# Two graph attention layers on one core: turns, value products and fills in other slots

### What does this kernel compute?

```python
h = maximum(layernorm(x), 0)
# layer 0, per head
q, k, v = h @ Wq, h @ Wk, h @ Wv
p0 = softmax(where(adj, q @ k.T * 64**-0.5, -3.4e38))
x = x + (p0 @ v) @ Wo + bo
h = maximum(layernorm(x), 0)
# layer 1, per head
m = h @ map_w.T + map_b
n = m / norm(m)
cos_adj = (n @ n.T) * ~mask > 0.1
p1 = softmax(where(mask, -1e10, (m @ q_w.T + q_b) @ (m @ k_w.T + k_b).T / 32**0.5)) * keep
a = cos_adj * p1
x = x + relu((a @ (h @ gcn_w.T + gcn_b)) @ gcn_W.T / (a.sum(-1) + 1))
```

### What does the change do?

Turns move from five to six slots behind their unit, and value products from seven to eight slots behind their step, which ends them in the second slot of a step (pattern position 1) instead of the first (position 0). The short bodies at the start keep the old distances. The ring of probability buffers has eight places instead of seven. Every fill and side step of the full bodies has a new slot.

```diff
--- before.py
+++ after.py
@@ -27,34 +27,38 @@
 N_SLOTS = STEPS * len(PATTERN)
 
 HEAD_SLOTS = {-2: 12, -1: 2 * STEPS, 0: 34}
-PROB_RING = 7
+PROB_RING = 8
 TURN_RING = 9
 WORK_BANKS = 2
 SCORE_BANKS = 4
 
-LAG_COS, LAG_SELECT, LAG_TURN, LAG_PV = 2, 2, 5, 7
+LAG_COS, LAG_SELECT = 2, 2
+
+
+LAG_TURN, LAG_PV = 6, 8
+HEAD_LAG_TURN, HEAD_LAG_PV = 5, 7
 
 
 FILLS = (
-    ("k0", 1, 1, 1), ("v0", 1, 0, 6), ("out_proj", 0, 1, 7), ("v0", 1, 1, 8), ("finish", -2, 1, 9),
-    ("h1_turn", 0, 0, 10), ("h1_turn", 0, 1, 11), ("mv", 0, 0, 14), ("mv", 0, 1, 15), ("mv", 0, 2, 17), ("mv", 0, 3, 19),
-    ("q1", 0, 0, 21), ("k1", 0, 0, 23), ("n_turn", 0, 0, 26), ("q1", 0, 1, 27), ("k1", 0, 1, 29), ("finish", -1, 0, 32),
-    ("h0_turn", 2, 0, 33), ("h0_turn", 2, 1, 34), ("q0", 2, 0, 37), ("k0", 2, 0, 39), ("n_turn", 0, 1, 40),
-    ("out_proj", 1, 0, 44), ("q0", 2, 1, 46),
+    ("k0", 1, 1, 3), ("out_proj", 0, 1, 8), ("v0", 1, 0, 9), ("v0", 1, 1, 10), ("finish", -2, 1, 11),
+    ("h1_turn", 0, 0, 12), ("h1_turn", 0, 1, 12), ("mv", 0, 0, 15), ("mv", 0, 1, 16), ("mv", 0, 2, 17), ("mv", 0, 3, 18),
+    ("q1", 0, 0, 21), ("k1", 0, 0, 23), ("n_turn", 0, 0, 24), ("q1", 0, 1, 27), ("k1", 0, 1, 30), ("finish", -1, 0, 33),
+    ("h0_turn", 2, 0, 34), ("h0_turn", 2, 1, 35), ("q0", 2, 0, 39), ("k0", 2, 0, 40), ("n_turn", 0, 1, 41),
+    ("out_proj", 1, 0, 45), ("q0", 2, 1, 46),
 )
 
 
 STEPS_AT = (
     ("mask1", -1, 3, 1), ("mask0", 1, 3, 1),
     ("factors", -2, 1, 3),
-    ("ln1_stats", 0, 1, 7), ("ln1_apply", 0, 1, 7),
-    ("m_square", 0, 0, 14), ("m_square", 0, 1, 15), ("m_sums", 0, 0, 16), ("m_norms", 0, 0, 16), ("n_scale", 0, 0, 17),
-    ("m_square", 0, 2, 18), ("m_square", 0, 3, 20), ("m_sums", 0, 1, 21), ("m_norms", 0, 1, 21), ("n_scale", 0, 1, 22),
-    ("ln0_stats", 2, 0, 26), ("ln0_apply", 2, 0, 26), ("ln0_stats", 2, 1, 28), ("ln0_apply", 2, 1, 28),
+    ("ln1_stats", 0, 1, 8), ("ln1_apply", 0, 1, 8),
+    ("m_square", 0, 0, 15), ("m_square", 0, 1, 16), ("m_sums", 0, 0, 17), ("m_norms", 0, 0, 17), ("n_scale", 0, 0, 18),
+    ("m_square", 0, 2, 18), ("m_square", 0, 3, 19), ("m_sums", 0, 1, 20), ("m_norms", 0, 1, 20), ("n_scale", 0, 1, 21),
+    ("ln0_stats", 2, 0, 25), ("ln0_apply", 2, 0, 25), ("ln0_stats", 2, 1, 26), ("ln0_apply", 2, 1, 26),
     ("factors", -1, 0, 27),
-    ("mask0", 2, 0, 27), ("mask1", 0, 0, 31), ("add_bo", 1, 0, 32), ("mask0", 2, 1, 35), ("mask1", 0, 1, 36),
-    ("q1_parts", 0, 1, 38), ("k1_parts", 0, 1, 39),
-    ("mask0", 2, 2, 42), ("mask1", 0, 2, 45),
+    ("mask0", 2, 0, 30), ("mask1", 0, 0, 31), ("add_bo", 1, 0, 32), ("mask0", 2, 1, 36),
+    ("q1_parts", 0, 1, 37), ("k1_parts", 0, 1, 38), ("mask1", 0, 1, 39),
+    ("mask0", 2, 2, 42), ("mask1", 0, 2, 43),
     ("ln1_stats", 1, 0, 45), ("ln1_apply", 1, 0, 45),
 )
 
@@ -124,7 +128,7 @@
         for k in self.bodies:
             self.first[k] = total
             total += HEAD_SLOTS.get(k, N_SLOTS)
-        self.units, self.unit_at, self.of = [], [None] * total, {}
+        self.units, self.unit_at, self.turn_at, self.of = [], [None] * total, [None] * total, {}
         self.fills = [[] for _ in range(total)]
         self.steps = [[] for _ in range(total)]
         counts = {"X": 0, "Y": 0}
@@ -142,6 +146,7 @@
                     counts[kind] += 1
                     self.units.append(u)
                     self.unit_at[self.slot(k, s)] = u
+                    self.turn_at[self.slot(k, s) + (HEAD_LAG_TURN if k in HEAD_SLOTS else LAG_TURN)] = u
                     self.of[kind, g, step, j] = u
                     ended[k, step] = self.slot(k, s)
 
@@ -159,7 +164,7 @@
                         self.steps[self.slot(k, s)].append((task, k + ahead, part))
             for step in range(STEPS):
                 if (k, step) in ended:
-                    self.fills[ended[k, step] + LAG_PV].append(("pv", k, step))
+                    self.fills[ended[k, step] + (HEAD_LAG_PV if k in HEAD_SLOTS else LAG_PV)].append(("pv", k, step))
 
         self.by_bank = [t for here in self.fills for t in here]
         early = [(task, g, part) for here in HEAD_FILLS.values() for task, g, part, _ in here if task in SPLIT_BY_DVE]
@@ -621,9 +626,8 @@
                 u = plan.lagged(a, LAG_COS)
                 if u and u.kind == "Y":
                     cosines(u)
-                u = plan.lagged(a, LAG_TURN)
-                if u:
-                    turn_weights(u)
+                if plan.turn_at[a]:
+                    turn_weights(plan.turn_at[a])
                 for key in plan.fills[a]:
                     fill(key)
 
@@ -833,8 +837,8 @@
                     nc.scalar.activation(dst[0], raw, ACT.Identity).then_inc(split_high, 1)
 
             for k, s, a in plan.walk():
-                if plan.lagged(a, LAG_TURN):
-                    copy_turned(plan.lagged(a, LAG_TURN))
+                if plan.turn_at[a]:
+                    copy_turned(plan.turn_at[a])
                 if plan.unit_at[a]:
                     exp(plan.unit_at[a])
                 for key in plan.fills[a]:
```

### Where does the old version spend its time?

The page is one execution under the profiler, slowest core; times in us unless marked ns, Lnnn a source line. Parts: engine busy times, 40 slices in busy tenths (PEclk is TensorE's granted clock), DMA queues, the critical chain, the costliest instruction groups (busy, mean ns, idle before and its releaser), DMA issues.

```text
span 1567.5 us, 42645 instructions
## 1 busy us (share of the span) xinstructions
PE 1478.9 (94%) x15148; PEld 1131.9 (72%) x15148; DVE 1083.2 (69%) x3412; ACT 1135.1 (72%) x2696; POOL 891.9 (57%) x1192
## 2 busy tenths in 40 slices
PE   6988999999999999999999999999999999999897
PEld 4666777777777777777677777777777677777765
DVE  5535766677676776766677676776767677677787
ACT  3544787777777777787777777777777777778687
POOL 3566755737467474754737467474754737464520
PEclk9988999999999999999999999999999999999999
DMA  4004332243212433232243212433223243313250
GB/s 135 15 15 188 117 126 98 109 149 122 109 55 109 149 122 123 84 127 103 109 149 122 109 55 109 149 122 123 88 115 110 109 149 115 116 35 143 95 229 15
DMA packets 88959, 173.17 MB, mean 110 GB/s; under 512 B 12464, under 2 KB 55984, under 8 KB 88752
## 3 DMA queue, kind: packets, MB, share of 16 engines
q1 hardware_dynamic: 88752, 170.46, 29.4%
HBM read 27.81 MB, written 8.39 MB: 23 GB/s over the span
## 4 chain that ended last, share of the span: by engine, by line
PE 66%; POOL 18%; ACT 8%; issue 5%; DVE 2%; DMA 0%; POOLq 0%; DVEq 0%; ACTq 0%
PE work L464 15%; PE turn L444 15%; PE score L477 8%; PE score L487 6%; PE work L515 5%; PE score L482 5%; PE work L521 4%; ACT prob L776 4%; PE work L599 4%; PE work L444 3%; POOL inv_norm L932 3%; POOL prob L955 2%; POOL parts L904 2%; POOL h_low L904 2%; POOL tok L864 2%
## 5 line engine op out<-in xcount | busy, mean ns | idle before, releaser
L642 DVE CUSTOM_DVE_ANT_0 prob<-score,mask_sb 128x512 f32<-128x512 f32 x768 | 522.3, 683 | 325.8 <-PE score L482 211.3
L776 ACT ACTIVATE prob<-prob,row_min 128x512 f32<-128x512 f32 x768 | 561.5, 731 | 108.4 <-DVE row_min L642 105.1
L785 ACT COPY prob_t<-turn 128x512 f32<-128x512 f32 x768 | 448.1, 585 | 251.3 <-PE turn L444 249.0
L444 PE MATMUL turn<-ident,prob 128*128 128x128 f32 x3072 | 466.3, 274 | 41.7 <-POOL prob L955 26.3
L444 PEld LDWEIGHTS turn<-ident,prob 128*128 128x128 f32 x3072 | 372.5, 140 | 152.6 <-POOL prob L955 39.6
L654 DVE SCALAR_TENSOR_TENSOR prob<-score,prob 128x512 f32<-128x512 f32 x512 | 350.6, 687 | 5.8 <-ACT prob L776 2.7
L955 POOL TENSOR_SCALAR prob<-prob,sum 128x512 f32<-128x512 f32 x256 | 177.2, 696 | 168.8 <-DVE sum L650 160.4
L482 PE MATMUL score<-stacks 128*128 128x512 f32 x512 | 237.0, 463 | 1.2 <-DVE row_min L642 1.1
L487 PE MATMUL score<-stacks 128*128 128x512 f32 x512 | 219.9, 437 | 0.9 <-DVE prob L654 0.8
L487 PEld LDWEIGHTS score<-stacks 128*128 128x128 f32 x512 | 96.7, 189 | 91.4 <-issue 85.1
L776 ACT ACTIVATION_READ_ACCUMULATOR prob<-prob,row_min 128x1 f32 x768 | 150.8, 196 | 0.0
(11 more groups left out here) (103 smaller groups left out, 2055.2 us busy)
## 6 DMA issues: line engine op xcount, KB each, us to landing
stacks<-parts SPq DMA_DIRECT2D x384, 256.0 KB, 2.5
stacks<-parts SPq DMA_DIRECT2D x256, 128.0 KB, 2.3
tok<-x_dram SPq DMA_DIRECT2D x16, 512.0 KB, 3.9
adj_raw<-adj_dram SPq DMA_DIRECT2D x32, 256.0 KB, 4.8
x_kept<-x_dram SPq DMA_DIRECT2D x16, 512.0 KB, 4.2
out_dram<-x_kept SPq DMA_DIRECT2D x16, 512.0 KB, 3.0
tok_v<-wq_dram SPq DMA_DIRECT2D x1, 256.0 KB, 4.1
tok_v<-wk_dram SPq DMA_DIRECT2D x1, 256.0 KB, 5.7
```

What stands on the lines that cost most here:

```text
L444: return nc.tensor.transpose(dst, src, ident[:, :])
L642: nc.vector.tensor_tensor_reduce(out=prob[:, r, :], in0=score_bank[plan.score_ring[u.n] % SCORE_BANKS][:, :], in1=(mask0, mask1)[layer][:, ...
L776: nc.scalar.activation(prob[:, r, :], prob[:, r, :], ACT.Exp, bias=row_min[:, r:r + 1], scale=-1.0, accum_out=total).then_inc(exped, 1)
L785: nc.scalar.copy(prob_t[:, u.n % TURN_RING].rearrange("p c q -> p (c q)"), turn_bank[u.n % 2][:, :]).then_inc(turn_copied, 1)
```

### How long did it take before?

| | |
|---|---|
| median of 3 runs | 1570.17 us (1569.96 to 1571.16) |
| the profiled execution: own time | 1569.24 us |
| its span | 1567.5 us |
| TensorE matmuls busy | 1478.9 us, 94% of the span |
| TensorE weight loads busy | 1131.9 us, 72% |
| VectorE busy | 1083.2 us, 69% |
| ScalarE busy | 1135.1 us, 72% |
| GpSimd busy | 891.9 us, 57% |
| chain that ended last | TensorE 66%, GpSimd 18%, ScalarE 8%, issue 5%, VectorE 2% |
| mean granted TensorE clock | 0.993 |

### Faster or slower?

The edit hardly moved the run time (+0.39%).

| | before | after |
|---|---|---|
| median | 1570.11 us (1569.48 to 1571.16, 6 runs) | 1576.26 us (1575.26 to 1578.01, 6 runs) |
| ratio to before | | 1.0039, 95% interval 1.0026 to 1.0052 |
| the profiled execution: own time | 1569.24 us | 1575.26 us |
| its span | 1567.5 us | 1573.5 us |
| mean granted TensorE clock | 0.993 | 0.987 |

The kernel became 0.4% slower.

A forecast was written before the change was run, and what follows sets the result against it. The prediction took TensorE to bound the steady stages, with only its gaps able to shrink. It summed 1570 - 16 - 3 - 7 + 5 = 1549 us, likely between 1529 and 1571.

The forecast's parts named there:

- TensorE bounds, only its gaps can shrink: Steady stages: TensorE is busy 94% of the span and its matmul work stays the same, so only gaps can shrink.
- Turns one slot later: Turns' waits for GpSimd's normalising of layer 0's probabilities: some 16 of 26.3 us expected back.
- The waits for turned copies: Turns' 13.3 us of waits for ScalarE's copies of turned weights: left unchanged, given two turn banks and ScalarE's queue.
- the other waits: Value products' waits for low halves (7.2 us) and a bank (4.4 us), among others: 3 us taken off.
- Gaps between kinds of matmul: Products directly ahead of layer 0's pair save one border with 128x128 work in 112 steps: 0.06 us each, 7 us.
- the price of the new fill places: Both h1 turns in one slot, products next with two work banks, shorter distance from scaling to n_turn: 5 us cost.
- The way to be slower: Crowded slots add about 1.5 us bank wait in 14 full bodies, turns still late: 1581 us; slower by over 0.2%, 0.14.

### Why was the prediction wrong?

**The outcome.** Forecast was 1549 us (1529 to 1571), faster; measured 1576.26 us against 1570.11, slower by 0.4%. The main cause is one fill: n_turn of part 0 (the transposes of layer 1's normalised features) in slot 24, four slots behind the sums of the squares, with the split of q1 between the power and the scaling in GpSimd's queue. TensorE stood 2.2 us there in each full body and 4.8 us in the first body without layer 0, 36.4 us in all. With n_turn alone moved to slot 26 the kernel took 1525.12 us, 0.973 of before: the place cost 3.1%, and the rest of the change was a gain of 2.7%, 42 us.

**What bounds the kernel.** "TensorE bounds, only its gaps can shrink" held as far as it goes. No engine got other work; the gains are gaps on TensorE, and the loss is a gap and the lower clock behind it.

**Turns one slot later.** 16 of the 26.3 us of waits for GpSimd's normalising were forecast to go, 22.4 went. The waits for turned copies, forecast to stay, fell from 13.3 to 7.8 us. In their place turns wait 9.1 us for VectorE's selection, where they waited 0.4 us before. The 3 us forecast for the other waits came out as 4.9 us less for low halves and 1.2 us more for a bank. In all TensorE's waits fell from 81.9 to 62.4 us once n_turn stood in slot 26, and the granted clock there was that of before (0.992 and 0.993).

**Gaps between kinds of matmul.** Counted at 7 us, because products (32-column) and pair (64-row) differ from each other too. They pay nothing more for that: the pair starts 0.98 us behind the second half of the products, just as a turn does there (0.98 us). Putting the turn between them again cost 21 us (1525.12 to 1546.23). Of these some 11 us are the border, 0.15 us in 54 of the 112 steps and less where a wait of either kernel overlaps it, and 6.1 us are longer waits of the products. So the term was too small, by a factor of about one and a half if only the border is counted. The row that it was read from is no measure of it: TensorE's idle time ahead of the pair with nothing to wait for was 33.8 us before, 26.7 us with n_turn in slot 26 and 23.3 us with the turn between products and pair, in the kernel that is 21 us slower. The Trainium skill (TensorEngine Tiling (Array Packing), Key Properties) says that a change of tiling mode, not of tile alone, drains TensorE. The trace agrees so far that a border has a price of 0.15 us; it doesn't show a second drain between two modes that follow each other directly.

**The step that failed: the price of the new fill places.** It was put at 5 us for "both turns of h1 in one slot" and "a shorter distance from scaling to n_turn" together. The first has hardly a price: the waits in the slots of the two turns and of the products behind them are 0.18 and 0.38 us per body, and the products waited 0.34 us before too. The second cost about 49 us. The rows for it were in the trace of before: GpSimd's power takes 2.93 us, the split of q1 1.9 us, the scaling 1.05 us, and the scaling ended some 1.5 us ahead of n_turn. There the split stood ahead of the power; the new places put it between power and scaling. The sum asked for was power, split and scaling behind each other from the time the sums are ready, against the slots left on TensorE. With the scaling put ahead of the split, and nothing else changed, the wait per full body fell from 2.23 to 0.42 us and the time to 1538.81 us.

**The clock, which the prediction didn't have.** After the wait of 2.2 us the granted clock fell to 0.51 for 3.5 us in 6 of the 14 full bodies, and such a body grew from 92.99 to 94.58 us. With the wait at 0.42 us, or gone, the full bodies had no fall. Why it fell in some bodies and not in others with the same wait isn't shown. The Trainium skill (TensorE: Matmul & The Clock Gate, HAM oscillation) tells of a wait in every round of a loop that lets the gate fall each time; here it fell in 6 of 14 rounds, though the wait stood in all of them.

**The sum of the loss.** The change back to slot 26 took 48.7 us off the span (1573.5 to 1524.8): 40.2 us in the twelve bodies between the marks, 10.8 us behind them, less 2.3 us ahead of them. Of the 3.35 us of a body 2.38 us are the wait by starts (from the turn to n_turn 2.82 us in slot 24, 0.44 us in slot 26), about 0.7 us are the clock (five falls of 1.6 us in these twelve bodies), and 0.28 us are a later turn, which then waits for ScalarE's copy (0.59 us behind the cosine instead of 0.31).

**The way to be slower** was sought in bank waits of 1.5 us in the crowded slots and in turns that stay late. Neither came; the named shorter distance did, and was priced only as a detail.

**What stays open.** With n_turn in slot 26 the new fill places do no more for the time than the old ones one slot later (0.9729 and 0.9739 of before). They are 5.7 us shorter in twelve full bodies and 6.5 us longer from body 13 to the end, most of it where layer 1 is alone; which fill does that wasn't tried. Of the gain of 42 us, 19.5 us are waits and some 11 us the border; the rest wasn't taken apart. Nor was the other direction, the old distances under the new places.

### What carries over to other kernels?

When a fill moves in a fixed order, price each of its inputs by the queue of the engine that makes it: everything that this engine has in its queue between the input's own input and the input, at its measured duration, against the slots left. Here a wait of 2.2 us in each body of 93 us was 2.4% by itself, and the clock fell behind it in six of fourteen bodies. And a small change for the worse can hide a large gain: here +3.1% on -2.7%, told apart by one number in a table of slots.

### What did the runs show of the hardware?

- Value products on 32 columns directly ahead of a matmul on 64 rows pay one border with plain 128x128 work less, 0.15 us in each of 54 steps and some 11 us in 112; the pair starts 0.98 us behind the products' second half, as a 128x128 turn does.
- A wait of 2.23 us on a TensorE that is otherwise busy was followed about 1.4 us later by 3.5 us at a granted clock of 0.51, but only in 6 of 14 bodies of 93 us; waits of 0.42 us in the same place had no such fall behind them in any of the 14.
- GpSimd's power on 128x16 elements took 2.93 us, almost three times its multiplication of 128x512 elements (1.05 us).
